# Two adapter gathers instead of four, one load of query weights, and turned keys inside a projection

## The diff under test

The adapter is gathered in two parts of 512 KB. The first half of group 0's query weights no longer goes through GpSimd's queue: SyncE loads the whole 1 MB after adapter part 0 has landed, and GpSimd's gathers of the cache follow the adapter's directly. One of the small row loads moves from ScalarE's queue to SyncE's, ahead of x. In the first two groups the second query projection is cut in two, and between its parts the cached keys are turned (group 0), or the new keys and the first queries (group 1). In those groups the inverse roots are made for two heads at a time, and the subtraction of the mask waits for its own half. Some operations of the first two steps change places, and the idle-time warm-up products are 1 before x (3 before) and 2 before each adapter part (1 before).

```diff
...
 MASKED = 1e30
 LARGEST = 3e38
 
-ADAPTER_PARTS = 4
+ADAPTER_PARTS = 2
 CPA = HC // ADAPTER_PARTS
 
 
...
         x_loaded = sem("x_loaded")
         adapter_loaded = [sem(f"adapter_loaded{i}") for i in range(ADAPTER_PARTS)]
         wkv_loaded = [sem(f"wkv_loaded{i}") for i in range(2)]
-        wq_first_loaded = sem("wq_first_loaded")
         wq_loaded = [sem(f"wq_loaded{i}") for i in range(2)]
         wo_loaded = [sem(f"wo_loaded{i}") for i in range(2)]
         kv_loaded = [sem(f"kv_loaded{i}") for i in range(len(KV_PARTS))]
...
                 sp.dma_start(wo_raw[:, s, :, :], out_w_t[g]).then_inc(wo_loaded[s], 16)
 
             sp.dma_start(ints_sb[:, :], ints).then_inc(ints_loaded, 16)
+            sp.dma_start(rows[:, HALF + DIM:], k_norm_w.partition_broadcast(1)).then_inc(rows_loaded, 16)
             sp.dma_start(xT[:, :, :], x_t).then_inc(x_loaded, 16)
 
 
             sp.wait_ge(adapter_loaded[0], 16)
-            sp.dma_start(w_raw[:, 0, :, QW // 2:QW], qkv_w_t[0, :, :, QW // 2:QW]).then_inc(wq_loaded[0], 16)
+            sp.dma_start(w_raw[:, 0, :, 0:QW], qkv_w_t[0, :, :, 0:QW]).then_inc(wq_loaded[0], 16)
 
             sp.wait_ge(wq_loaded[0], 16)
             load_w(1)
...
             def add_terms(a, b, done):
                 pool.tensor_tensor(roped[:, a:b, :], term_a[:, a:b, :], term_b[:, a:b, :], ALU.add).then_inc(done, 1)
 
-            def inverse_rms(m, heads, squared, pieces, mean_done, done):
-                pool.wait_ge(squared, pieces * (m + 1))
+            def inverse_rms(m, heads, squared, squares_before, roots_before, mean_done, done):
+                pool.wait_ge(squared, squares_before)
                 pool.tensor_scalar(mean_sq[:, heads], sum_sq[:, heads], 1.0 / DIM, EPS, ALU.mult, ALU.add
                                    ).then_inc(mean_done, 1)
-                pool.wait_ge(mean_done, m + 1)
+                pool.wait_ge(mean_done, roots_before + 1)
                 pool.tensor_tensor(rstd[:, m % 2, heads], mean_sq[:, heads], minus_half[:, heads], ALU.pow).then_inc(done, 1)
 
             def inverse_rms_k(m):
-                inverse_rms(m, slice(QPG, QPG + 1), k_squared, 1, k_mean_done, k_rstd_done)
-
-            def inverse_rms_q(m):
-                inverse_rms(m, slice(0, QPG), q_squared, Q_PIECES, q_mean_done, q_rstd_done)
+                inverse_rms(m, slice(QPG, QPG + 1), k_squared, m + 1, m, k_mean_done, k_rstd_done)
+
+            def inverse_rms_q(m, i=0):
+
+                _, a, b = q_banks(m)[i]
+                inverse_rms(m, slice(a, b), q_squared, Q_PIECES * m + b // HPP, q_turns(m) + i, q_mean_done, q_rstd_done)
 
             def cached_v(n):
                 part, columns = value_columns(n)
...
                 pool.tensor_tensor(vc_lo[:, n % 2, :, :], cached_v(n), vc_hi[:, n % 2, :, :].bitcast(F32), ALU.subtract
                                    ).then_inc(vc_lo_done, 1)
 
-            pool.dma_start(w_raw[:, 0, :, 0:QW // 2], qkv_w_t[0, :, :, 0:QW // 2]).then_inc(wq_first_loaded, 16)
             pool.wait_ge(kv_at_done, 1)
             gather_kv(0, range(CC))
             gather_kt(-1, 0)
...
             def first_rotations():
                 inverse_rms_k(0)
                 gather_kv(1, range(0, 1))
+                inverse_rms_q(0, 0)
                 cached_v_high(0)
-                inverse_rms_q(0)
+                inverse_rms_q(0, 1)
                 cached_v_low(0)
                 gather_kv(1, range(1, 2))
 
...
                 rope_sum_k(1)
                 normalise(0, 2)
                 rope_sum_q(1, 0)
+                inverse_rms_q(1, 0)
                 gather_kv(1, range(2, 3))
-                inverse_rms_q(1)
+                normalise(0, 3)
                 rope_sum_q(1, 1)
-                normalise(0, 3)
+                inverse_rms_q(1, 1)
                 gather_kv(1, range(3, CC))
 
             def last_scores():
...
         def _(act):
             act.dma_start(rows[:, 0:HALF], inv_freq.partition_broadcast(1)).then_inc(rows_loaded, 16)
             act.dma_start(rows[:, HALF:HALF + DIM], q_norm_w.partition_broadcast(1)).then_inc(rows_loaded, 16)
-            act.dma_start(rows[:, HALF + DIM:], k_norm_w.partition_broadcast(1)).then_inc(rows_loaded, 16)
             act.dma_start(w_raw[:, 0, :, QW:], qkv_w_t[0, :, :, QW:]).then_inc(wkv_loaded[0], 16)
 
             def wq_high(g, c):
...
                 exponent(0, 2)
                 square_q(1, 0)
                 cached_keys_high(1)
-                exponent(0, 3)
                 new_keys_high(1)
                 queries_high(1, 0)
+                exponent(0, 3)
                 square_q(1, 1)
 
             def outputs_high(p):
...
                     exponent(n, 0)
                 if nxt:
                     square_k(m)
-                if n == 1:
-                    queries_high(1, 1)
                 if prev:
                     probs_high(p, 0)
                     probs_high(p, 1)
                     if n == 1:
+                        queries_high(1, 1)
 
                         wo_high(p, 0)
                         wo_high(p, 1)
...
                                   ).then_inc(wo_lo_dve, 1)
 
             def shift(n, h):
+                if h in [a for _, a, _ in q_banks(n)]:
+                    dve.wait_ge(q_rstd_done, q_turns(n) + [a for _, a, _ in q_banks(n)].index(h) + 1)
                 if h == 0:
-                    dve.wait_ge(q_rstd_done, n + 1)
                     if n >= 2:
 
                         dve.wait_ge(p_turned, KC * (n - 1))
...
                     invert(n, 0)
                 if nxt and m > 0:
                     new_v_low(m)
+                if prev:
+                    probs_low(p, 0)
+                if cur:
+                    shift(n, 1)
+                if prev:
+                    probs_low(p, 1)
                 if n == 1:
                     queries_low(1, 1)
-                if prev:
-                    probs_low(p, 0)
-                if cur:
-                    shift(n, 1)
-                if prev:
-                    probs_low(p, 1)
-                if n == 1:
                     wo_low(p, 0)
                 if nxt and m > 0:
                     rope_q(m, 0)
...
                 else:
                     pe.wait_ge(wq_lo_pool, wq_pool_before(g) + c - WQ_DVE + 1)
 
-            def project_whole(m, psum, columns, done):
-
-                for c in range(HC):
+            def project_whole(m, psum, columns, done, chunks=range(HC)):
+
+                for c in chunks:
                     if m == 0 and c == 0:
                         pe.wait_ge(yT_act, 1)
                     if m == 0 and c == HC // 2:
                         pe.wait_ge(yT_dve, 1)
                     last = pe.matmul(psum, yT[:, c, :], w_raw[:, m % 2, c, columns], start=(c == 0), stop=(c == HC - 1))
-                last.then_inc(done, 1)
+                if HC - 1 in chunks:
+                    last.then_inc(done, 1)
 
             def project(psum, columns, done, wait_for_chunk):
                 for c in range(HC):
...
 
                     pe.wait_ge(q_terms, Q_PIECES * m + j)
                 if m < NATIVE:
-                    if m == 0 and j == 0:
-                        pe.wait_ge(wq_first_loaded, 16)
-                    elif m == 0 or j == 0:
+                    if j == 0:
                         pe.wait_ge(wq_loaded[m % 2], 16 * (m // 2 + 1))
                     project_whole(m, q_half(m, j), columns, q_done)
                     return
...
                         wait_for_query_weight(m, c)
 
                 project(q_half(m, j), columns, q_done, wait_for_chunk)
+
+            def project_q_around(m, turns):
+
+                columns = slice(HPP * DIM, QPG * DIM)
+                project_whole(m, q_half(m, 1), columns, q_done, range(0, HC // 2))
+                turns()
+                project_whole(m, q_half(m, 1), columns, q_done, range(HC // 2, HC))
 
             def turn_probs(p, c):
                 if c == 0:
...
                     last = pe.transpose(ps_pv[:, c * P:(c + 1) * P], yT[:, c, :], ident[:, :])
                 last.then_inc(y_turned, 1)
 
+            def turn_rotated():
+
+                turn_new_keys(1)
+                turn_queries(1, 0)
+
             def first_scores():
 
                 scores(0, 0)
...
                 project_q(1, 0)
                 scores(0, 3)
                 turn_cached_keys(1)
-                project_q(1, 1)
-                turn_new_keys(1)
-                turn_queries(1, 0)
+                project_q_around(1, turn_rotated)
 
             def first_rotations():
                 project_kv(0)
                 project_q(0, 0)
-                project_q(0, 1)
-                turn_cached_keys(0)
+                project_q_around(0, lambda: turn_cached_keys(0))
                 turn_new_keys(0)
                 turn_queries(0, 0)
                 turn_y()
...
                     scores(n, 0)
                 if nxt:
                     project_kv(m)
```

(15 more changed lines are left out.)

## The computation

```python
x = x + einsum('bij,bkj->bik', x, weight[adapter_ids])       # 8 sequences x 128 rows x 512, adapter 512x512 of 16
q, k, v = x @ Wq.T, x @ Wk.T, x @ Wv.T                       # 32 query heads, 8 key/value heads, 128 wide
q, k = rope(rmsnorm(q) * q_norm_w), rope(rmsnorm(k) * k_norm_w)   # positions cache_seqlens + row
k_all = concat(k_cache[block_table], k)                      # 512 cached keys in pages of 32, then 128 new ones
v_all = concat(v_cache[block_table], v)
scores = where(valid, q @ k_all.T / sqrt(128), -1e30)        # cached keys valid below cache_seqlens
out = x + (softmax(scores) @ v_all) @ Wo.T
```

## Where the time went without the edit

| what | before |
|---|---|
| median of 3 runs | 168.67 us (167.94 to 169.38) |
| the profiled execution's own time | 169.83 us |
| its span on the slowest core, core 1 | 168.0 us |
| spans of cores 0 to 7 | 164.4, 168.0, 166.9, 165.2, 164.9, 163.3, 165.9, 165.7 us |
| mean granted clock, core 1 / core 0 | 0.977 / 1.000 |
| busy on core 1: PE, DVE, ACT, POOL | 93%, 73%, 64%, 78% |
| HBM read, written | 27.53 MB, 1.31 MB |

### Profiler output for the unedited kernel

How to read it: one execution, slowest core, us unless ns; L and a number is a source line. 1 busy time by engine, 2 the same in 40 slices (tenths; PEclk the granted TensorE clock), 3 DMA queues, 4 the chain that set the end, 5 groups by cost and what they waited for, 6 DMA issues and landing times.

```text
span 168.0 us, 2827 instructions; the slowest of 8 cores (163.3 to 168.0 us)
## 1 busy us (share of the span) xinstructions
PE 156.5 (93%) x925; PEld 136.8 (81%) x925; DVE 123.5 (73%) x290; ACT 108.3 (64%) x294; POOL 131.1 (78%) x149
## 2 busy tenths in 40 slices
PE   5694698998999999999999999999999999999992
PEld 1284587996998899889988999899989998987891
DVE  3270237785897888797887999798979997788741
ACT  3040225564985977698678877788778876786540
POOL 6876052997799999999699989999999989993060
PEclk9999569999999999999999999999999999999998
DMA  4999977999989370629999737060005100520001
GB/s 37 270 267 320 302 240 140 302 338 335 321 319 318 127 250 12 237 79 284 280 305 359 259 110 270 4 224 25 0 0 193 60 0 0 176 82 0 0 0 62
DMA packets 12932, 29.02 MB, mean 173 GB/s; under 512 B 884, under 2 KB 5750, under 8 KB 11894
## 3 DMA queue, kind: packets, MB, share of 16 engines
q1 hardware_dynamic: 10704, 22.55, 41.7%
q0 software_dynamic: 1680, 5.77, 11.7%
q10 hardware_dynamic: 534, 0.53, 1.0%
HBM read 27.53 MB, written 1.31 MB: 172 GB/s over the span
## 4 chain that ended last, share of the span: by engine, by line
PE 81%; ACT 5%; another core or an unknown queue 4%; DVE 3%; DMA 2%; POOL 2%; issue 1%; ACTq 0%; DVEq 0%; POOLq 0%
PE ps_late L1138 12%; PE ps_early L1185 6%; PE ps_early L1212 5%; PE ps_early L1205 5%; PE ps_early L1206 5%; PE ps_scores L1105 5%; PE ps_scores L1118 5%; PE ps_scores L1110 5%; PE ps_out L1252 4%; PE ps_out L1253 4%; PE ps_out L1256 4%; PE ps_turn L1185 4%; PE ps_late L1146 3%; PE ps_late L1145 3%; PE ps_late L1144 3%
## 5 line engine op out<-in xcount | busy, mean ns | idle before, releaser
L411 POOL TENSOR_SCALAR probs<-probs,row_inv 128x640 f32<-128x640 f32 x32 | 33.9, 1061 | 2.6 <-DVE row_inv L833 2.4
L570 ACT ACTIVATE probs<-probs,lowest 128x640 f32<-128x640 f32 x32 | 26.7, 834 | 9.3 <-DVE lowest L825 9.3
L825 DVE CUSTOM_DVE_ANT_0 probs<-ps_scores,mask,rstd 128x640 f32<-128x640 f32 x28 | 24.6, 880 | 10.2 <-PE ps_scores L1118 9.4
L405 POOL TENSOR_TENSOR wo_lo<-wo_raw,wo_hi 128x512 fp32r<-128x512 f32 x16 | 21.2, 1330 | 11.2 <-ACT wo_hi L565 11.2
L1138 PE MATMUL ps_late<-w_raw,yT 128*128 128x256 f32 x96 | 25.3, 413 | 3.6 <-ACT yT L656 3.6
L1138 PEld LDWEIGHTS ps_late<-w_raw,yT 128*128 128x128 f32 x96 | 19.6, 210 | 6.5 <-issue 3.8
L565 ACT ACTIVATE wo_hi<-wo_raw 128x512 fp32r<-128x512 f32 x32 | 18.9, 636 | 2.8 <-PE ps_out L1256 2.8
L812 DVE TENSOR_TENSOR wo_lo<-wo_raw,wo_hi 128x512 fp32r<-128x512 f32 x16 | 16.9, 1069 | 1.2 <-ACT wo_hi L565 1.2
L837 DVE TENSOR_TENSOR pT_lo<-ps_early,pT_hi 128x512 fp32r<-128x512 f32 x22 | 15.2, 689 | 3.2 <-ACT pT_hi L578 2.8
L1105 PE MATMUL ps_scores<-kT_hi,qT_hi 128*128 128x320 f32 x56 | 14.6, 342 | 1.1 <-ACT qT_hi L615 1.1
L400 POOL TENSOR_TENSOR w_lo<-w_raw,w_hi 128x512 fp32r<-128x512 f32 x10 | 14.9, 1505 | 0.0
(11 more groups left out here) (171 smaller groups left out, 427.9 us busy)
## 6 DMA issues: line engine op xcount, KB each, us to landing
wo_raw<-out_w_t SPq DMA_DIRECT2D x8, 1024.0 KB, 5.6
w_raw<-qkv_w_t SPq DMA_DIRECT2D x7, 1024.0 KB
w_raw<-qkv_w_t SPq DMA_DIRECT2D x8, 512.0 KB, 6.7
kt_turned<-kt_raw SPq DMA_DIRECT2D x1, 1024.0 KB, 5.3
w_raw<-qkv_w_t ACTq DMA_DIRECT2D x1, 512.0 KB, 5.2
w_raw<-qkv_w_t POOLq DMA_DIRECT2D x1, 512.0 KB
probs<-x_t SPq DMA_DIRECT2D x1, 256.0 KB, 4.0
out<-out_sb SPq DMA_DIRECT2D x2, 128.0 KB, 1.8
```

Of the source, the lines that this page charges most:

```text
L405: pool.tensor_tensor(wo_lo[:, h, :], wo_raw[:, g % 2, h, :], wo_hi[:, h, :].bitcast(F32), ALU.subtract).then_inc(wo_lo_pool, 1)
L411: pool.tensor_scalar(row, row, row_inv[:, n % 2, h:h + 1], 1.0, ALU.mult, ALU.mult).then_inc(normed, 1)
L570: act.activation(row, row, ACT.Exp, bias=lowest[:, n % 2, h:h + 1], scale=-1.0, accum_out=row_sum[:, n % 2, h:h + 1]).then_inc(exp_done, 1)
L825: dve.tensor_tensor_reduce(probs[:, s, h, :].rearrange("p (j k) -> p j k", j=2), score_banks(n, h)[:, :, 0:KHALF], mask[:, :].rearrange("p ...
```

## Timing with the edit

Change in run time: +1.4%.

The changed kernel takes 170.85 us (median of 4, 170.44 to 171.91), the kernel before 168.72 us (median of 4): a ratio of 1.0137, 95% interval 1.0074 to 1.020. It is slower by about 2 us, outside the predicted range. The profiled execution took 170.44 us; its cores span 165.8, 167.5, 166.8, 167.4, 166.7, 168.6, 167.7 and 165.0 us.

A forecast was written before the change was run, and what follows sets the result against it. Up to about 42 us TensorE was taken to wait for transfers and short ScalarE and GpSimd chains, then to be busy without gaps. Gains of 0.3 + 1.4 = 1.7 us gave 167.0 us, range 164.6 to 169.8 us.

The forecast's parts named there:

- The bytes are the same, so I count the start as 0.3 us better: Kernel start: cache gathers some 3 us earlier, against query weights maybe 1 us later and a doubled adapter part; 0.3 us gain.
- The second step: First two groups: reordered operations remove waits of TensorE, together 1.4 us.
- the four terms named: TensorE waits: 0.46 us before first scores, 0.68 us in group 1, 0.16 us at fourth normalisation, about 0.2 us around it.
- The waits of 0.46 and 0.68 us: Before first scores, ScalarE's key copy leaves the 0.46 us wait; in group 1, early turning removes the 0.68 us wait.
- what the slowest core gains early should stay: After about 42 us TensorE is busy without gaps, so earlier gains on the slowest core should last to the end.
- The way to the other side: Start, slowest core: larger adapter parts and gathers delay y and query weights 2 to 3 us; 170.5 us; over 1% slower 0.18.

## Review

### Why the prediction was wrong

The forecast was 167.0 us, a gain of 1.7 us. The kernel took 170.85 us against 168.72 us.

- **The main cause.** The change leaves the DMA engines half idle from 18 to 22 us: busy shares of 0.42 and 0.51 over the cores, against 0.90 and 0.92 before. From 28 to 50 us they are busy almost without a gap in both kernels (0.98 and 0.99), so what was not moved early stays missing: 0.60 MB less at 34 us (8.13 against 8.73 MB). The weights of group 3 (a group is one key/value head with its four query heads) are rounded on ScalarE 1.6 us later, the last normalisation of group 1 starts 1.1 us later, and the mean span of the profiled execution is 1.4 us longer. Two gates (waits that hold back the issue of later loads) make the gap. SyncE issues group 1's weights only when group 0's query weights have landed in whole, which went from 17.4 to 19.6 us; and group 2's weights wait for group 0's query projection, the first half of which went from 19.5 to 22.8 us, so that they are issued at 25.4 us, where it was 21.4 us. In the kernel before, issuing group 1's weights 1.9 us later, and nothing else, lengthened the mean span of cores 4 to 7 by 1.34 us (standard error 0.33) and that of all cores by 1.13 us (0.25), though the slowest core, at a lowered clock, by only 0.4 us. In the changed kernel, loading the first half of the query weights ahead of the cache's gathers again and issuing group 1's weights as soon as y is copied brought it to 168.64 us beside 168.87 us for the kernel before, ratio 0.999 (0.9949 to 1.003). These weights then go out 2 us earlier than in the kernel before, so this shows that the loads' issue decides, and not that the rest of the change is free.
- **The step that failed: "The bytes are the same, so I count the start as 0.3 us better".** The sum of bytes was the same, and the times at which they can be asked for were not. The forecast saw that the first half of the query weights shares the queues with the cache and allowed 1 us; it landed 4.4 us later (19.5 against 15.1 us in the mean of cores 4 to 7). It saw that part 0 of the adapter is twice as large and gave this no price, and nothing was said of the loads that wait behind the query weights. The gathers that begin 3.3 us earlier do move more by 18 us (4.21 against 3.86 MB). They only bring forward the moment at which nothing is asked for.
- **Why the weights came so late.** SyncE issues their load when part 0 of the adapter has landed, and this part is twice as large: the issue went from 8.45 to 9.86 us in the mean of the cores, which is 1.4 of the 2.2 us by which the whole query weights came later. The rest is a megabyte in place of half of one in this load, beside gathers that start earlier; on core 5 it took from 9.87 to 19.63 us, where the half before took from 8.11 to 15.96 us. With half of the weights in SyncE's load and the other half on GpSimd's queue, SyncE's half alone still landed at 18.9 to 20.3 us. The Trainium skill, page "DMA: Bandwidth & Descriptors", section "Queues, rings and completion order", says that each DMA engine goes round between the queues that hold work, a packet at a time. The trace agrees that they share: from 14 to 18 us core 5 of the changed kernel moved 0.83 MB of SyncE's queue and 0.46 MB of GpSimd's. Why the half in SyncE's load needed no less time than the whole is not shown.
- **The second step: the new orders of operations, counted as 1.4 us** (the four terms named, 0.46, 0.68, 0.16 and 0.2 us, add up to 1.5 us). The waits of 0.46 and 0.68 us were there and went, for a new one of 0.6 us on GpSimd's sum. With the new orders alone, and all loads as before, the time of the slowest core fell by 1.35 us, but on cores at a lowered clock that was also slightly higher than beside it; cores 4 to 7 gained 0.26 us (standard error 0.27), all eight 0.90 us (0.20). So the size of this term stays open; it is no loss. The premise "what the slowest core gains early should stay" failed: with the orders alone, ScalarE of one core waited 3.99 us for group 3's weights, 2.22 us of it passed on to TensorE. A gain of TensorE stays only if the transfers come earlier too.
- **The way to the other side** (y and the query weights late by 2 to 3 us, TensorE idle and at the lower clock, 170.5 us) had the time and half of the facts. The weights were late, y was not (14.52 against 14.55 us), and the idle time and the clock were not what cost most: with 14 filling products the clock stayed at 1.00 and the loss was 1.84 us; with the first half of the query weights on GpSimd's queue again TensorE did not wait for that half at all and the loss was 1.73 us. The changed kernel lost 2.26 us on the same chip, each with a standard error of 0.2 to 0.3 us.

Shown by runs: the later issue by itself costs; taking away the wait alone or the lowered clock alone gives back about 0.5 us at most, and both repairs together give all back. Not borne out: repairing one gate alone. With group 1's weights issued after the keys the loss on cores 4 to 7 was 0.47 us, but the slowest core, at a lowered clock, stayed 1.5% over the kernel before. Issued still earlier, once y was copied, the gap moved to 24 to 28 us and the spans kept all of the loss, on another chip; why is open.

### What to carry to other kernels

Where the first part of a kernel is bound by its transfers, look at the DMA share slice by slice, and ask of every load not only when it lands but which later loads wait for it to land. A load on which others are gated should come early, and a wait that only paces loads should hang on something that comes before the queues run dry. A wait of TensorE that can be seen and taken away may be no gain while another engine, further on, waits for a transfer that comes no earlier.

### What the runs showed of the hardware that was not expected

- Eleven profiles (the kernel before, the changed kernel twice, and eight variants) line up by one number: the megabytes moved at 34 us. From 7.90 to 9.27 MB the last normalisation of group 1 starts from 56.94 down to 52.41 us; a straight line through the eleven has a slope of -2.9 us per MB and a correlation of -0.96. At a share of 1.00 the engines moved 0.32 to 0.33 MB per us with eight cores loading (core 7 of the changed kernel, 28 to 50 us: share 1.01, 329 GB/s), which makes 3.1 us per MB.
- A wait of 1.6 us for the query weights left TensorE at 2.4 GHz (core 7 of the changed kernel: granted clock 1.00, eight products in 1.99 us); one of 3.8 us was followed by eight products at 1.2 GHz (core 5: granted clock 0.50, 3.78 us). Keeping the clock at 1.00 there left a loss of 1.84 us.
